# Idle products on TensorE, an earlier values' product and an earlier turn in a two-layer transformer kernel

## Chip, core and metric

The kernel runs on one core of one Trainium2 chip. The metric is the device time of one execution in microseconds (us); the kernel before has a median of 774.43 us.

## What is computed

The input is 8 sequences of 512 rows of 128 numbers. Four layers follow one another, each added to its input: attention with one head and a fixed mask; a gated mixture of 16 experts with a capacity; attention with one head without mask; and a last block with attention of 16 heads, a layer norm, one of four experts for each row and a second layer norm. The change lies in the last block:

```
x = x + _L0_attn_ref(_layernorm(x), ...)
x = x + _L0_ffn_ref(_layernorm(x), ...)
x = x + _L1_attn_ref(_layernorm(x), W_qkv)
x = x + _L1_ffn_ref(_layernorm(x), ...)

# _L1_ffn_ref: 16 heads of width 8, B = 8, T = 512
probs = softmax(q k' * 8 ** -0.5);  attn = (probs v) @ Wo + bo
x = _layer_norm(src + attn, ln1_g, ln1_b)
expert_idx = remainder(floor(x @ router_w + router_b), 4)
ff_out[row] = relu(x @ W1[e] + b1[e]) @ W2[e] + b2[e]   for the row's expert e
return _layer_norm(x + ff_out, ln2_g, ln2_b)
```

## The kernel before

Each engine runs its own program, written out in order; semaphores join them. TensorE's is `one_head_pe`, `first_pe` (16 experts), `one_head_pe` again, `heads_pe` and `second_pe` (the four experts). `keep_busy(to, width, times)` (L279) issues products of the identity with weights, f32, 128x128 by `width` columns, into a PSUM bank that nobody reads. The kernel before calls it at the start, at the end of the gates and before the second attention, and nowhere in the last block.

**Heads (`heads_pe`, L1031).** The 8 sequences have 4 groups of heads each, and each group takes 8 steps, so 256 steps `u`. `units(u)` (L954) lists what a step issues; the same list drives TensorE, ScalarE (`heads_act`) and VectorE (`heads_dve`). "S" is a piece of the scores (L1054, two f16 products 32x128 by 512) whose row maxima VectorE takes (L1274, over two banks, 128x1024); the negated maxima go back through a transposing DMA into `qs2`. "T" is a piece of the turned scores (L1065) that already holds the maxima, whose exponentials ScalarE takes (L1149). The mix (L1079, at the end of a step, `halves(u)`) multiplies the exponentials with the values in bank 7 (`MIX`). S runs LEAD = 13 steps ahead of T. In the 13 steps of lead, `u` from -13 to -1, only S pieces are issued, one a step, and at `u == 4 - LEAD` = -9 the product of the first values, ("V", 0, 0), L1107, 8 instructions, which ScalarE copies to `vh` (L1164).

**Rings.** S and some others ("RK", "BT", "WO") share a ring of two pairs of banks (0 and 1, 2 and 3): the n-th waits for `s_free` of the one two before it, which VectorE gives after its maxima. T, "xT", "Q", "K", "V" and "AT" share banks 4, 5 and 6, freed by ScalarE (`t_free`). Steps 3, 5, 8 and 10 of a sequence also hold the next sequence's "xT" (L1098), "Q" and "K" (L1102) and "V" (L1107).

**Key sums.** For each sequence ScalarE forms the router's key sums (`key_sums`, L1175, L1178, four activations with a sum) at step `key_step` of the next one, which is 26, or 20 for the last, so at `u` = 244. The last S piece, ("S", 31, 7), is issued at `u` = 242. Four steps after a key step "RK" may follow (L1008 to L1027, `rank_products`), small products that wait for VectorE's choice of experts (L1198 to L1204).

**Results' chain and the units (`second_pe`, L1544).** After the last mix ScalarE copies `MIX` to `otm` (L1173); TensorE transposes it (`results(0)`, `results(1)`, L1581), VectorE divides (L1704, L1705), TensorE transposes again (`turned_results`, L1588), ScalarE copies (L1643), TensorE multiplies with Wo (`outputs`, L1594). VectorE then takes the residual, the layer norm, the keys and the choice of expert of the last sequence (L1711 to L1740, L1198 to L1204), and TensorE the ranks (L1015 to L1027). Between them lie the U1 = 19 units of 256 rows each: `turn(u)` transposes the gathered rows (L1550), ScalarE copies them (`rows_copy`, L1617), `hidden(u)` (L1558, four products 128x128 by 256), ScalarE's relu (L1627), `outer(u)` (L1571, eight products 128x128 by 128). TensorE's order before is results(0), results(1), turned_results, turn(0), outputs, then for each `u` from 0: hidden(u), turn(u + 1), outer(u - 1), and after u = 1 the ranks. ScalarE's order is copy for outputs, rows_copy(0), and for each `u`: relu(u), rows_copy(u + 1), normal(u - 2). SP loads the rows and weights of the units; GpSimd scatters rows and results by indirect DMA.

Of the kernel before, what the change touches and what calls it, by code (L numbers as in the profile page):

```python
# [20 lines left out]
P = 128  # L21
B = 8
S = 512
# [9 lines left out]
PAIR = 2 * P  # L33
U1 = 19
# [11 lines left out]
G = 4  # L46
# [29 lines left out]
def build(nc, x_in, w_in, r_in, c_in, pack0_in, pack1_in, out):  # L76
# [5 lines left out]
    with ctx:  # L82
# [7 lines left out]
        bank = [psum[:, i * 512:(i + 1) * 512] for i in range(8)]  # L90
# [188 lines left out]
        def keep_busy(to, width, times):  # L279

            for _ in range(times):
                nc.tensor.matmul(to[:, 0:width], W("ident"), w_all[:, 0:width], start=True, stop=True)  # L282
# [661 lines left out]
        LEAD = 13  # L944
        STEPS = B * G * 8
# [6 lines left out]
        MIX = bank[7]  # L952

        def units(u):  # L954

            if u < 0:
                at = [("S", (u + LEAD) // 8, (u + LEAD) % 8)]
                if u == 4 - LEAD:
                    at.append(("V", 0, 0))
                return at  # L960
            if u >= STEPS:
                return []
            n, i = u // 8, u % 8
            b, g = n // G, n % G
            at = [("T", n, 2 * i)]
            if u + LEAD < STEPS:
                at.append(("S", (u + LEAD) // 8, (u + LEAD) % 8))
            at.append(("T", n, 2 * i + 1))
            if b + 1 < B:
                ahead = {(0, 3): "xT", (0, 5): "Q", (1, 0): "K", (1, 2): "V"}  # L970
                if (g, i) in ahead:
                    at.append((ahead[g, i], b + 1, 0))
            if b > 0:
                behind = {(0, 3): ("BT", 0), (0, 5): ("BT", 1), (0, 6): ("AT", 0), (0, 7): ("AT", 1),
                          (1, 0): ("WO", 0), (1, 2): ("WO", 1)}
                if (g, i) in behind:
                    at.append((behind[g, i][0], b - 1, behind[g, i][1]))
            if b in ROUND_OF and u % 32 == key_step(b) + 4:
                at.append(("RK", ROUND_OF[b], 0))
            return at  # L980
# [3 lines left out]
        def key_step(b):  # L984

            return 20 if b == B - 1 else 26
# [5 lines left out]
        def halves(u):  # L992

            m = (u - 3) // 2
            if m < 0 or m >= B * G * 4 or u < 3:
                return []
            if u % 2:
                return [(m, 0)] if m % 8 else []
            return [(m, 1)] if m % 8 else [(m, 0), (m, 1)]

        END = STEPS + 3
        T_NO, S_NO = {}, {}
# [28 lines left out]
        def heads_pe(pe):  # L1031
            s = M
# [97 lines left out]
            for u in range(-LEAD, END):  # L1130
                for unit in units(u):
                    do(unit)
                for m, half in halves(u):
                    mix(m, half)

# [408 lines left out]
        def second_pe(pe, s):  # L1544
            def turn(u):
                pe.wait_ge(s[f"g{u % NR}"], 16 * (u // NR + 1))
                if u >= 2:
                    pe.wait_ge(s["hb"], u - 1)
                for t in range(2):
                    ins = nc.tensor.transpose(bank[3 * (u % 2) + 1][:, t * P:(t + 1) * P], rg[:, u % NR, t, 0:D], W("ident"))  # L1550
                ins.then_inc(s["xT_ps"], 1)

            def hidden(u):
                pe.wait_ge(s["xT"], u + 1)
                pe.wait_ge(s[f"w{u % NX}"], 16 * (u // NX + 1))
                for c in range(HC):
                    w = slot_of(u)[:, c * P:(c + 1) * P]
                    ins = nc.tensor.matmul(bank[3 * (u % 2) + c // 2][:, (c % 2) * PAIR:(c % 2 + 1) * PAIR],  # L1558
                                           w, exT[:, u % 2, :], start=True, stop=True)
                    if c % 2:  # L1560
                        ins.then_inc(s["hb_ps" if c > 1 else "ha_ps"], 1)

            def outer(u):
                if u >= 2:
                    pe.wait_ge(s["yr"], u - 1)
                for t in range(2):
                    for c in range(HC):
                        if t == 0 and c % 2 == 0:
                            pe.wait_ge(s["hb" if c else "ha"], u + 1)
                        w = slot_of(u)[:, H + c * D:H + (c + 1) * D]  # L1570
                        ins = nc.tensor.matmul(bank[3 * (u % 2) + 2][:, t * D:(t + 1) * D],  # L1571
                                               hT[:, u % 2, c, t * P:(t + 1) * P], w,
                                               start=(c == 0), stop=(c == HC - 1))
                ins.then_inc(s["y_ps"], 1)

            def results(k):
                pe.wait_ge(M["otm"], 2 * B)
                for a in range(2):
                    for half in range(2):
                        at, t = 2 * a + half, 2 * k + a  # L1580
                        ins = nc.tensor.transpose(bank[6 + k][:, at * P:(at + 1) * P], otm[:, half, t * P:(t + 1) * P],  # L1581
                                                  W("ident"))
                ins.then_inc(Z["results_ps"], 1)

            def turned_results():
                pe.wait_ge(Z["results"], 2)
                for t in range(T):
                    ins = nc.tensor.transpose(bank[6][:, t * P:(t + 1) * P], ath[:, t, :], W("ident"))  # L1588
                ins.then_inc(Z["turned_ps"], 1)

            def outputs():
                pe.wait_ge(Z["turned"], 1)
                for t in range(T):
                    ins = nc.tensor.matmul(bank[7][:, t * P:(t + 1) * P], atT[:, t // 2, t % 2 * P:(t % 2 + 1) * P], W("oh"),  # L1594
                                           start=True, stop=True)
                ins.then_inc(Z["outputs_ps"], 1)

            pe.wait_ge(M["s_free"], len(S_NO))
            results(0)
            results(1)  # L1600
            turned_results()
            turn(0)
            outputs()
            for u in range(U1 + 1):
                if u < U1:
                    hidden(u)
                if u + 1 < U1:
                    turn(u + 1)
                if u >= 1:
                    outer(u - 1)  # L1610
                if u == 1:
                    rank_products(len(ROUNDS) - 1, bank[6]).then_inc(Z["ranks_ps"], 1)

        def second_act(act, s):
            def rows_copy(u):
                act.wait_ge(s["xT_ps"], u + 1)
                nc.scalar.copy(exT[:, u % 2, :], bank[3 * (u % 2) + 1][:, 0:PAIR]).then_inc(s["xT"], 1)  # L1617

            def relu(u):
                act.wait_ge(s[f"w{u % NX}"], 16 * (u // NX + 1))  # L1620
                if u >= 2:
                    act.wait_ge(s["y_ps"], u - 1)
                for c in range(HC):
                    if c % 2 == 0:
                        act.wait_ge(s["hb_ps" if c else "ha_ps"], u + 1)
                    at = H + HC * D + c
                    ins = nc.scalar.activation(hT[:, u % 2, c, :],  # L1627
                                               bank[3 * (u % 2) + c // 2][:, (c % 2) * PAIR:(c % 2 + 1) * PAIR],
                                               ACT.Relu, bias=slot_of(u)[:, at:at + 1])
                    if c % 2:  # L1630
                        ins.then_inc(s["hb" if c > 1 else "ha"], 1)

            def normal(u):
                act.wait_ge(s["nmr"], u + 1)
                if u >= 2:
                    act.wait_ge(s["yo"], u - 1)
                for t in range(2):
                    ins = nc.scalar.activation(yn[:, u % 2, t, :], yr[:, u % 2, t, :], ACT.Identity,
                                               bias=nmr[:, u % 2, t:t + 1], scale=rs1[:, u % 2, t:t + 1])
                ins.then_inc(s["yn"], 1)  # L1640

            act.wait_ge(Z["turned_ps"], 1)
            nc.scalar.copy(atT[:, :, :], bank3(6, 2, PAIR)).then_inc(Z["turned"], 1)  # L1643
            rows_copy(0)
            for u in range(U1 + 2):
                if u < U1:
                    relu(u)
                if u + 1 < U1:
                    rows_copy(u + 1)
                if u >= 2:  # L1650
                    normal(u - 2)
# [321 lines left out]
```

## Time and profile before

| | us |
|---|---|
| median of 3 runs | 774.43 |
| lowest, highest | 771.9, 778.91 |
| the profiled execution | 776.05 |
| its span, first to last instruction | 774.3 |

Busy in the span: TensorE 704.8 us (91%), VectorE 574.9 (74%), ScalarE 487.3 (63%), GpSimd 428.7 (55%). The mean granted clock of TensorE is 0.96 of full speed. How to read it: the profiled execution takes 1.75 us more than its span, which lies before the first and after the last instruction, and it is 1.62 us above the median of the runs. The ends of matmuls are modelled, so that two in a row seem to overlap; the distance from start to start is the safer measure. "[0.50 <-ACT ...]" behind a row is the idle time of the engine before it and what ended it. The stages of the last block are the lead (319 to 334 us), the heads (to 676), the results' chain (to 682), the units (to 757) and the last deliveries.

### The profile page before, as it was taken

How to read it: one execution, taken by the hardware profiler on the slowest of the kernel's cores; microseconds unless marked ns; L12 is line 12 of the kernel's file. 1: busy time of each engine (PE TensorE's matmuls, PEld its weight loads, DVE VectorE, ACT ScalarE, POOL GpSimd, SP SyncE). 2: the span in 40 equal slices, each digit the busy share in tenths (PEclk: the TensorE clock that was granted, in tenths of full speed). 3: DMA queues.
4: the chain of work that ended last, by engine and by line, in shares of the span. 5: the costliest groups of instructions: out<-in, count | busy, mean ns of one | idle time of the engine just before them, and what ended most of it. 6: DMA issues, size and time to landing. Idle time of an engine off the chain costs nothing.

```text
span 774.3 us, 15953 instructions
## 1 busy us (share of the span) xinstructions
PE 704.8 (91%) x5765; PEld 428.4 (55%) x5765; DVE 574.9 (74%) x1317; ACT 487.3 (63%) x1071; POOL 428.7 (55%) x502
## 2 busy tenths in 40 slices
PE   6999987899988999789999989999999989889991
PEld 3767666799846778523343424343343423379990
DVE  6578887233255764789989898989899899468762
ACT  2645544133124656359989888989789888846771
POOL 4366787600068865313183745868187845427874
PEclk9999999899999999869999999999899999999996
DMA  5899200187411001103040301313042321268850
GB/s 168 306 421 417 119 22 30 40 219 225 116 34 34 18 8 28 28 14 69 16 69 15 63 14 37 61 56 67 11 69 70 62 29 57 96 194 250 282 180 19
DMA packets 82158, 78.12 MB, mean 101 GB/s; under 512 B 54805, under 2 KB 72334, under 8 KB 79648
## 3 DMA queue, kind: packets, MB, share of 16 engines
q1 hardware_dynamic: 76992, 66.22, 30.0%
q0 software_dynamic: 4800, 9.82, 3.9%
q10 hardware_dynamic: 288, 1.06, 0.4%
q8 instruction: 46, 0.75, 0.4%
q14 instruction: 32, 0.26, 0.1%
HBM read 33.95 MB, written 31.68 MB: 85 GB/s over the span
## 4 chain that ended last, share of the span: by engine, by line
PE 52%; DVE 33%; issue 5%; POOL 4%; ACT 4%; DMA 1%; POOLq 0%; SPq 0%; DVEq 0%; ACTq 0%
DVE qrows L1274 26%; PE psum L373 6%; PE psum L1079 6%; PE psum L396 6%; PE psum L885 4%; PE psum L873 4%; PE psum L1065 3%; PE psum L383 3%; PE psum L1558 3%; PE psum L282 2%; ACT shared L1149 2%; PE psum L1571 2%; PE psum L1102 2%; PE psum L360 1%; PE psum L1107 1%
## 5 line engine op out<-in xcount | busy, mean ns | idle before, releaser
L1274 DVE TENSOR_REDUCE qrows<-psum 128x2 f16<-128x1024 f32 x256 | 296.1, 1223 | 15.8 <-PE psum L1054 14.5
L1149 ACT ACTIVATE shared<-psum 128x512 f32<-128x512 f32 x512 | 267.1, 602 | 46.9 <-PE psum L1065 44.4
L1079 PE MATMUL psum<-shared,vh 128*32 128x256 f32 x2048 | 164.5, 400 | 0.1
L1065 PE MATMUL psum<-qs,ks 32*128 32x512 f16 x512 | 143.4, 397 | 3.0 <-ACT shared L1149 3.0
L1054 PE MATMUL psum<-ks,qs 32*128 32x512 f16 x512 | 103.6, 405 | 12.3 <-DVE qrows L1274 11.4
L1065 PEld LDWEIGHTS psum<-qs,ks 32*128 32x128 f16 x512 | 41.8, 91 | 111.9 <-ACT shared L1149 70.7
L500 ACT ACTIVATE pr<-psum,nmax 128x512 f32<-128x512 f32 x64 | 44.1, 689 | 67.0 <-DVE nmax L623 65.5
L396 PEld LDWEIGHTS psum<-vv,pr 128*128 128x128 f32 x512 | 65.6, 192 | 21.2 <-issue 20.8
L1079 PEld LDWEIGHTS psum<-shared,vh 128*32 128x32 f32 x2048 | 42.8, 109 | 55.6 <-issue 40.4
L785 POOL DMA_INDIRECT x_rows<-expert_rows,slot_all x32 | 33.0, 1033 | 70.0 <-DMA expert_rows<-yo 61.4
L396 PE MATMUL psum<-vv,pr 128*128 128x128 f32 x512 | 67.7, 276 | 0.0
L1378 POOL TENSOR_TENSOR qT<-qT,r_all 128x512 f32<-128x512 f32 x7 | 8.9, 1267 | 98.6 <-ACT qT L1155 98.6
L623 DVE TENSOR_REDUCE nmax<-psum 128x1 f32<-128x512 f32 x64 | 43.3, 686 | 21.1 <-PE psum L373 20.9
L507 ACT COPY pr<-psum 128x512 f32<-128x512 f32 x64 | 37.7, 589 | 20.2 <-PE psum L383 20.0
L1780 POOL DMA_INDIRECT out<-yo,ids x38 | 39.1, 1030 | 13.0 <-issue 8.5
L1054 PEld LDWEIGHTS psum<-ks,qs 32*128 32x128 f16 x512 | 24.3, 91 | 37.5 <-DVE qrows L1274 23.8
L383 PE MATMUL psum<-w_all,pr 128*128 128x128 f32 x256 | 39.0, 275 | 3.4 <-ACT pr L500 3.4
L635 DVE SCALAR_TENSOR_TENSOR x_rows<-psum,rinv,x_rows 128x128 f32<-128x128 f32 x64 | 22.2, 350 | 26.2 <-PE psum L396 24.7
L1440 POOL DMA_INDIRECT slots<-x_rows,slot_all x28 | 27.7, 990 | 23.7 <-DVE slot_all L1216 16.0
L775 POOL DMA_INDIRECT slots<-x_rows,slot_all x32 | 31.8, 992 | 10.6 <-issue 8.6
L383 PEld LDWEIGHTS psum<-w_all,pr 128*128 128x128 f32 x256 | 30.5, 143 | 12.8 <-issue 8.2
L926 DVE TENSOR_SCALAR pr<-psum,shared 128x256 f32<-128x256 f32 x32 | 14.0, 479 | 30.1 <-PE psum L873 30.1
(276 smaller groups left out, 1326.4 us busy)
## 6 DMA issues: line engine op xcount, KB each, us to landing
slots<-rg SPq DMA_DIRECT2D x17, 1040.0 KB, 26.8
shared<-experts SPq DMA_DIRECT2D x30, 578.0 KB, 4.7
rg<-slots SPq DMA_DIRECT2D x19, 260.0 KB, 4.0
vh<-experts SPq DMA_DIRECT2D x5, 578.0 KB, 4.2
x_rows<-x SPq DMA_DIRECT2D x8, 256.0 KB, 2.8
slots<-rg SPq DMA_DIRECT2D x2, 1024.0 KB, 6.2
rg<-slots SPq DMA_DIRECT2D x16, 128.0 KB, 2.5
expert_rows<-yo SPq DMA_DIRECT2D x16, 128.0 KB, 4.2
```

The lines of the kernel that those rows point to most:

```text
L373: nc.tensor.matmul(bank[4 + t % 2][:, :], qT[:, t * P:(t + 1) * P], kT[:, :] if gated else xnT[:, :], start=True, stop=True).then_inc(s["s ...
L383: ins = nc.tensor.transpose(bank[6 + t % 2][:, c * P:(c + 1) * P], pr[:, t % 2, c * P:(c + 1) * P], W("ident"))
L396: ins = nc.tensor.matmul(bank[Z_BANK[t]][:, 0:D], prT[:, t % 2, c * P:(c + 1) * P], vv[:, c, :], start=(c == 0), stop=(c == T - 1))
L500: nc.scalar.activation(pr[:, t % 2, :], bank[4 + t % 2][:, :], ACT.Exp, bias=nmax[:, t:t + 1], accum_out=rsum[:, t:t + 1]).then_inc(s["p"], 1)
L507: nc.scalar.copy(prT[:, t % 2, :], bank[6 + t % 2][:, :]).then_inc(s["pt"], 1)
L623: nc.vector.tensor_reduce(nmax[:, t:t + 1], bank[4 + t % 2][:, :], AX, ALU.max, negate=True).then_inc(s["nmax"], 1)
L1054: ins = nc.tensor.matmul(bank[first + a], qs1[rows, par, g, t, :], ks[rows, par, g, :, :], start=True, stop=True)
L1065: nc.tensor.matmul(x, ks[rows, n // G % 2, n % G, c, :], qs2[rows, n % 2, :], start=True, stop=True).then_inc(s["t_full"], 1)
L1079: ins = nc.tensor.matmul(MIX[32 * j:32 * j + 32, part], vh[:, n // G % 2, at:at + 32], ptm[:, m % 4, j, part], start=(n % 2 == 0 and c == ...
L1149: ins = nc.scalar.activation(ptm[:, m % 4, k % 4, :], x, ACT.Exp, scale=SCALE_H)
L1274: return nc.vector.tensor_reduce(qrows[:, n // G % 2, n % G, t, 32 * j + 24:32 * j + 57:32], pair, AX, ALU.max, negate=True)
L1780: nc.gpsimd.indirect_dma_start(out=out, out_offset=bass.IndirectOffsetOnAxis(ap=ids[:, u % NI, t:t + 1], axis=0), in_=yo[:, u % NX, t, :], ...
```

## The change

1. In the lead the first values' product is issued at `u` = -12 (behind the second S piece) and no longer at -9.
2. In the steps -11 to -2, ten in all, TensorE issues one idle product of 256 columns into bank 7 after the step's S piece.
3. At `u` = 244, behind the step's T pieces and ahead of its mix, TensorE waits until the maxima of the last S piece are taken and issues three idle products of 256 columns into bank 1.
4. In the results' chain idle products go into bank 3: one of 256 columns before results(0), two of 256 after results(1), two of 128 after turn(0).
5. turn(1) is issued after outputs() and ahead of hidden(0), where it came behind hidden(0); ScalarE's rows_copy(1) comes right behind rows_copy(0) and ahead of relu(0). The later turns and copies stay where they were.

```diff
@@ units
-                if u == 4 - LEAD:
+                if u == 1 - LEAD:
                     at.append(("V", 0, 0))
@@ heads_pe
             for u in range(-LEAD, END):
                 for unit in units(u):
                     do(unit)
+                if 1 - LEAD < u < -1:
+                    keep_busy(MIX, PAIR, 1)
+                if u == STEPS - 32 + key_step(B - 1):
+                    pe.wait_ge(s["s_free"], S_NO["S", B * G - 1, 7] + 1)
+                    keep_busy(bank[1], PAIR, 3)
                 for m, half in halves(u):
                     mix(m, half)
@@ second_pe
             pe.wait_ge(M["s_free"], len(S_NO))
+            keep_busy(bank[3], PAIR, 1)
             results(0)
             results(1)
+            keep_busy(bank[3], PAIR, 2)
             turned_results()
             turn(0)
+            keep_busy(bank[3], P, 2)
             outputs()
+            turn(1)
             for u in range(U1 + 1):
                 if u < U1:
                     hidden(u)
-                if u + 1 < U1:
+                if 1 <= u < U1 - 1:
                     turn(u + 1)
                 if u >= 1:
                     outer(u - 1)
@@ second_act
             rows_copy(0)
+            rows_copy(1)
             for u in range(U1 + 2):
                 if u < U1:
                     relu(u)
-                if u + 1 < U1:
+                if 1 <= u < U1 - 1:
                     rows_copy(u + 1)
```

## Rows read from the trace of the kernel before

**Rows 1.** The page's part 4: shares of the span in the chain that ended last

```profile
PE 52%; DVE 33%; issue 5%; POOL 4%; ACT 4%; DMA 1%; POOLq 0%; SPq 0%; DVEq 0%; ACTq 0%
```

**Rows 2.** Windows from 321 to 345 us: stretch, length, busy (xinstructions), PEclk, DMA, GB/s

```profile
321.00:323.00 2.00, 0.39 (x2) 0.09 (x2) 2.00 (x3) 0.00 (x0) 1.93 (x1) 1.00 0.00 0
...
328.00:330.00 2.00, 0.84 (x4) 0.20 (x4) 2.00 (x3) 0.00 (x0) 0.00 (x0) 0.50 0.00 0
...
341.00:342.00 1.00, 1.00 (x16) 0.54 (x16) 0.94 (x2) 1.00 (x3) 0.00 (x0) 0.50 0.65 131
344.00:345.00 1.00, 1.00 (x14) 0.59 (x12) 0.73 (x1) 0.88 (x3) 0.00 (x0) 1.00 0.00 0
```

**Rows 3.** Timeline of the lead and the first steps: start, length, engine, line

```profile
321.74 4.62 DVE L1274 TENSOR_REDUCE qrows<-psum 128x2 f16<-128x1024 f32 x4
321.88 0.39 PE L1054 MATMUL psum<-ks,qs 32*128 32x512 f16 x2 [2.27 <-DVE qrows L1274]
...
324.68 2.08 PE L1107 MATMUL psum<-w_all,atT 128*128 128x128 f32 x8
...
327.34 14.97 DVE L1274 TENSOR_REDUCE qrows<-psum 128x2 f16<-128x1024 f32 x13 [0.99 <-PE psum L1054]
...
343.50 1.23 DVE L1274 TENSOR_REDUCE qrows<-psum 128x2 f16<-128x1024 f32 x1 [1.18 <-PE psum L1054]
...
350.88 1.16 PE L1107 MATMUL psum<-w_all,xnT 128*128 128x128 f32 x8
```

**Rows 4.** Timeline of TensorE in the units, 705 to 726 us

```profile
705.75 1.89 PE L1558 MATMUL psum<-exT,shared 128*128 128x256 f32 x8
707.48 0.38 PE L1550 MATMUL psum<-w_all,rg 128*128 128x128 f32 x2
...
717.76 1.99 PE L1558 MATMUL psum<-exT,shared 128*128 128x256 f32 x8 [0.31 <-ACT exT L1617]
...
721.60 1.89 PE L1558 MATMUL psum<-exT,shared 128*128 128x256 f32 x8
...
725.33 1.89 PE L1558 MATMUL psum<-exT,shared 128*128 128x256 f32 x8
```

**Rows 5.** Timeline around the last key sums

```profile
656.87 4.61 DVE L1274 TENSOR_REDUCE qrows<-psum 128x2 f16<-128x1024 f32 x4
...
661.89 1.07 PE L1079 MATMUL psum<-shared,vh 128*32 128x256 f32 x16
662.81 0.37 ACT L1178 ACTIVATE xg<-xg 128x128 f32<-128x128 f32 x1
...
663.98 4.07 ACT L1149 ACTIVATE shared<-psum 128x512 f32<-128x512 f32 x8
...
664.67 0.39 PE L1065 MATMUL psum<-qs,ks 32*128 32x512 f16 x1 [0.50 <-ACT shared L1149]
```

**Rows 6.** Timeline of the results' chain up to the last ranks

```profile
677.16 1.06 PE L1581 MATMUL psum<-w_all,otm 128*128 128x128 f32 x8 [0.80 <-ACT otm L1173]
...
679.49 0.66 PE L1588 MATMUL psum<-w_all,ath 128*128 128x128 f32 x4 [1.27 <-DVE ath L1705]
...
680.82 1.45 PE L1594 MATMUL psum<-w_all,atT 128*128 128x128 f32 x8 [0.46 <-ACT atT L1643]
...
682.07 3.32 PE L1558 MATMUL psum<-exT,vh 128*128 128x256 f32 x8
...
689.78 0.17 DVE L1204 TENSOR_TENSOR oh<-r_all,r_ef 128x16 f16<-128x16 f32 x1
...
690.41 0.17 PE L1015 MATMUL psum<-oh,c_all 128*128 128x16 f16 x1
```

**Rows 7.** Windows in the seventh sequence and in the first unit

```profile
635.00:636.00 1.00, 1.00 (x12) 0.20 (x8) 0.90 (x2) 0.60 (x2) 0.79 (x1) 0.50 0.00 0
682.00:684.00 2.00, 2.00 (x7) 1.64 (x6) 1.62 (x6) 0.00 (x0) 0.00 (x0) 0.50 1.01 319
```

**Rows 8.** Waits of TensorE in the heads: total, times, longest

```profile
PE psum L1015 <- DVE qrows L1274: 5.4, 3, 1.8
```

## The prediction

> **What bounds the kernel now.** I read the chain that ended last, then the granted clock by stretches, then the timeline at the four places that the change touches. The chain lies for 52% on TensorE and for 33% on VectorE [rows 1]. VectorE's share is the heads' row maxima. In the lead nothing else counts: four maxima in a row took 4.62 us and thirteen took 14.97, so 1.13 to 1.15 us each, while TensorE works 0.39 of 2 us [rows 2, 3]. What TensorE does in the lead is free as long as a score piece is there when VectorE wants it.
>
> The reader is to see two things in the lead. First, VectorE idles 0.99 us before the thirteen maxima: TensorE was in the values' product, 2.08 us from 324.68 [rows 3]. Second, the granted clock falls from 1.00 to 0.50 (from 2.4 to 1.2 GHz) after TensorE had been nearly idle around 322, is still 0.50 at 341 to 342, where TensorE is full, and is 1.00 at 344 [rows 2]. A second dip lies in the first unit: after the results' chain, in which TensorE waits 0.80, 1.27 and 0.46 us, the clock is 0.50 from 682 to 684, and hidden(0) takes 3.32 us [rows 6, 7]. Another hidden takes 1.73 from its start to the next turn (705.75 to 707.48), and a whole unit 3.73 (721.60 to 725.33) [rows 4].
>
> **Price of an idle product.** A hidden is four products of 128x128 by 256, f32, the shape of the wide idle product: 1.73 / 4 = 0.43 us at the full clock, twice that, 0.87, at the low one; 0.22 for 128 columns.
>
> **Values' product moved: -0.99.** At the new place it stands behind the second score piece, which needs no wait. At the full clock that shape takes 1.16 us (350.88) [rows 3]; begun at 319.6 it ends by 320.8, before TensorE wants the third piece at 321.88, which waits for VectorE. Even 2.08 us would just be covered. So VectorE's 0.99 us of idleness goes, and nothing takes its place. Bounds: 0 to 0.99 gained.
>
> **Ten idle products: -1.18.** At the full clock a step is a score of some 0.21 us and 0.43, so 0.64 in 1.13 us; VectorE's pace covers it. The maxima themselves don't get faster. What is gained comes later: with the low clock TensorE falls behind at steps 3 to 5, where the next sequence's turn, its queries and the first mix come together, and VectorE idles 1.18 us before 343.50 [rows 3]. Followed through at the full clock, the piece for that step comes just as VectorE gets free, so this wait goes, but the one after it stays, since the queries' products are long at any clock. Bounds from both sides: if the clock falls all the same, a score of 0.42 (0.84 us for two, rows 2) and an idle product of 0.87 make a step of 1.29, that is 0.16 more than VectorE's 1.13, 1.6 us lost in ten steps; the best is 1.5, by which the scores of steps 3 to 6 lie further apart in the timeline (338.81 to 345.12, 6.3 us) than their products would put them at the full clock (4.8). I take 1.18: TensorE now is over half busy in the lead where it was a fifth.
>
> **Key sums: +0.60.** The wait for the last maxima costs nothing, they end at 656.87 + 4.61 = 661.48 and the mix begins at 661.89. The three products take 1.30 us; behind them in TensorE's queue stand the mix and the next T pieces. ScalarE is in its key sums from 662.81 and wants a T piece at 663.98 [rows 5]. Before, that piece was issued at 662.9; now it comes at 661.89 + 1.30 + 1.01 = 664.20 and is complete some 0.39 later, so ScalarE waits 0.6. TensorE has one wait of 0.50 to give there, and from 664.67 it runs without a gap to the last mix. The clock was full in this stretch in this execution, so nothing is bought. Bounds: 0 to 1.30 lost; 0.60 by both engines' slack.
>
> **Results' chain: -0.75.** The idle products fit in the waits: 0.43 in 0.80 us; 0.87 from 678.22 to 679.09, before 679.49; 0.43 behind turn(0), before 680.82 [rows 6]. They cost nothing and should keep the clock. Then outputs takes 1.16 where it took 1.45: 0.29. hidden(0) gets 1.6 faster, but this doesn't come through: the ranks need VectorE's choice, made at 689.95, which hangs on outputs and not on the units. TensorE came to the ranks at 690.41, 0.46 late. So 0.29 + 0.46 = 0.75. For the same reason the turn(1) brought forward brings nothing by itself: it saves the wait for its copy ahead of hidden(1), and the time goes into the wait for the choice. Bounds: 0 to 1.6 gained.
>
> **What is late next: +1.00.** Between outputs and ranks TensorE has turn 0.22, hidden 1.73 twice, turn 0.22 and outer 1.79, sum 5.69; VectorE's way is 689.95 - 682.27 = 7.68. TensorE will wait 2.0 us at L1015. The trace has three such waits of 1.8 us each at this very line [rows 8], and the clock was low behind them, one of them at 635 to 636 [rows 7]. So I expect a low stretch as in hidden(0) now, 3.32 - 1.73 = 1.6 us, moved behind the ranks. The units after it have some slack: from 705.75 to 717.76 three units took 12.01 where 3 x 3.73 are 11.2 [rows 4], 0.8 of waits for VectorE and GpSimd, who are then ahead. I let 0.6 of the 1.6 go there. Bounds: 0 to 1.6.
>
> **Sum.** -0.99 - 1.18 + 0.60 - 0.75 + 1.00 = -1.32 us, all on the path: the heads are bound in turn by VectorE and TensorE, so what the lead gains passes through, and the last deliveries follow the last unit. The profiled execution, 776.05 us, would be 774.7 (span 773.0). It lies 1.62 us above the median; I take the difference from the median: 774.43 - 1.32 = 773.1.
>
> **The rivals.**
> - A, no low clock behind the ranks. For it: whether a wait of 2 us makes the clock fall may depend on when in the execution it comes, and before and behind it TensorE is full. Against it: three of three. Sum -2.32: 772.1.
> - B, the clock falls in the results' chain in spite of the products, most of whose neighbours are transposes. Then outputs stays as it was and the turn brought forward gives no more; TensorE still comes to the ranks on time (hidden(0) slow, but hidden(1) without its gap), 0.46 gained, the wait there is short and no new low stretch follows. -0.99 - 1.18 + 0.60 - 0.46 = -2.03: 772.4. The trace here can't tell: the chain's transposes are followed by a low clock, but its waits are there too. The Trainium skill, "TensorE: Matmul & The Clock Gate", Part 4, says that the full clock doesn't engage for transposes, which by itself speaks for B; no run here isolates it.
> - C, the other side. In the lead the clock falls as before and the idle products don't bring it back: ten steps of 1.29 us instead of 1.13. It decides from a low clock in all ten steps, and its price is 1.6 us in the lead, more than the 0.99 of the values' product. With the rest as in B: -0.99 + 1.6 + 0.60 - 0.46 = +0.75, 775.2. For it: a score's product uses 32 of the array's 128 rows [rows 3], and at 341 to 342 TensorE is full and the clock still low [rows 2]. Against it: idle products use the whole array, a step of 1.29 us would have no gap at all, and behind the full stretch at 341 the clock was back at 344 [rows 2].
> - D, the low stretches at the three earlier L1015 waits come or don't come at other steps, since all is shifted by 2 us. Nothing in the change does this, and it can add or take some 2 us.
>
> **How the numbers follow.** Forecast 0.35, A 0.22, B 0.16, C 0.12, D 0.15. The cases lie between 772 and 775; the three runs shown lie 7 us apart, D gives 2 us either way, and the unknown prices together 1.5 more, so the range is 769.0 to 776.5. A measurement of this kernel tells a change from none at about 1%, 7.7 us. No case reaches that: faster by more 0.05, within 0.92, slower by more 0.03.
>
> **What would show it right or wrong.** Right: VectorE's maxima in the lead in one row without the 0.99; granted clock 1.00 from 325 to 345; first mix some 2 us earlier; ScalarE idle about 0.6 us before 664; hidden(0) at 1.73 us; a wait of about 2 us before the last L1015, and 0.50 behind it. Wrong: a clock of 0.50 at 330 (C), the 1.18 still there, no wait at the key sums, or the last ranks not earlier relative to outputs. If the time moves by over 5 us, a mechanism that I don't have decides.

## The result and the profile after

The changed kernel takes 778.42 us (median of 20 runs, 773.39 to 782.42) where the kernel before takes 774.53 beside it (20 runs). The ratio is 1.0035, with a 95% interval from 1.0019 to 1.0051: slower by some 2.7 us by the ratio and by 3.9 by the medians. The forecast was 773.1, with a range up to 776.5. It was wrong in sign and by 5.3 us. The profiled execution took 778.21 us, its span 776.3.

In the rows below the line numbers of the changed kernels are a few higher than before: the maxima of L1274 stand at L1279, the hidden products of L1558 at L1563, and L282 is the idle product inside `keep_busy`. In a row of a window the third number from the end is the granted clock, 1.00 for 2.4 GHz and 0.50 for 1.2.

The timeline of the changed kernel in the lead, which answers to [rows 3]:

```profile
320.50 1.16 PE L1107 MATMUL psum<-w_all,atT 128*128 128x128 f32 x8
...
322.69 3.48 DVE L1279 TENSOR_REDUCE qrows<-psum 128x2 f16<-128x1024 f32 x3
322.84 0.39 PE L1054 MATMUL psum<-ks,qs 32*128 32x512 f16 x2 [1.19 <-DVE qrows L1279]
323.16 1.08 PE L282 MATMUL psum<-w_all 128*128 128x256 f32 x2
...
325.87 0.61 PE L1054 MATMUL psum<-ks,qs 32*128 32x512 f16 x2
326.41 1.22 PE L282 MATMUL psum<-w_all 128*128 128x256 f32 x2
...
327.56 0.61 PE L1054 MATMUL psum<-ks,qs 32*128 32x512 f16 x2
...
328.21 1.23 DVE L1279 TENSOR_REDUCE qrows<-psum 128x2 f16<-128x1024 f32 x1 [0.46 <-PE psum L1054]
...
339.39 0.85 PE L1054 MATMUL psum<-ks,qs 32*128 32x512 f16 x4
...
347.91 1.23 DVE L1279 TENSOR_REDUCE qrows<-psum 128x2 f16<-128x1024 f32 x1 [0.81 <-PE psum L1054]
```

The values' product at 320.50 is out of the way, as forecast, and VectorE's three maxima follow one another. But from 324 on a step lasts 1.69 us (325.87 to 327.56, and the same up to 339.39) and VectorE waits 0.46 us in each: the lead has become TensorE's. The product itself is 1.15 us from its start to the next score (326.41 to 327.56), not the 0.87 that I had taken for the low clock, and the score ahead of it is 0.54 (325.87 to 326.41), not 0.42. The view by windows shows the clock, and behind it stands the list of instructions of line 282 in 320 to 345 us (kind, count, min/median/max in ns):

```profile
322.00:323.00 1.00, 0.16 (x2) 0.09 (x2) 1.00 (x2) 0.28 (x1) 0.97 (x1) 1.00 0.00 0
324.00:340.00 16.00, 16.00 (x43) 5.69 (x43) 12.02 (x10) 0.00 (x0) 2.22 (x1) 0.50 0.04 8
328.00:329.00 1.00, 1.00 (x4) 0.50 (x2) 0.79 (x1) 0.00 (x0) 0.00 (x0) 0.50 0.00 0
...
346.00:347.00 1.00, 1.00 (x12) 0.39 (x8) 1.00 (x1) 0.91 (x2) 0.00 (x0) 0.50 0.56 114
348.00:349.00 1.00, 1.00 (x12) 0.88 (x15) 1.00 (x1) 0.99 (x3) 0.00 (x0) 1.00 0.00 0
```

```profile
L282 PEld LDWEIGHTS psum<-w_all x20: 186/288/338, 323.2 to 338.4; 128*128 128x128 f32 x20
L282 PE MATMUL psum<-w_all x20: 631/646/796, 323.2 to 338.8; 128*128 128x256 f32 x20
```

The clock falls at 323.3, where before it fell between 323.1 and 323.2, and stays low until 347.2 in spite of ten products that leave TensorE no idle time in the view. The reader is to see the two rows of line 282 together: the ten products are twenty matmuls with twenty loads, so each is two passes with a load of the f32 identity ahead of each. My reading, which no run isolates, is that in a lone product between two scores the first load has no neighbour to hide behind, and that in the units, where I took my price from [rows 4], it has.

The last key sums, the results' chain and the last ranks, answering to [rows 5, 6]:

```profile
663.75 1.56 PE L282 MATMUL psum<-w_all 128*128 128x256 f32 x6
...
665.24 1.07 PE L1079 MATMUL psum<-shared,vh 128*32 128x256 f32 x16
...
666.67 4.03 ACT L1154 ACTIVATE shared<-psum 128x512 f32<-128x512 f32 x8 [0.67 <-PE psum L1065]
...
682.07 0.66 PE L1593 MATMUL psum<-w_all,ath 128*128 128x128 f32 x4 [0.40 <-DVE ath L1715]
...
683.41 1.16 PE L1599 MATMUL psum<-w_all,atT 128*128 128x128 f32 x8
...
684.62 1.89 PE L1563 MATMUL psum<-exT,vh 128*128 128x256 f32 x8
...
692.47 0.18 PE L1015 MATMUL psum<-oh,c_all 128*128 128x16 f16 x1 [2.23 <-DVE oh L1209]
```

Read against before these rows give a ledger of this one execution. The first score starts 0.96 us later than before (320.17 against 319.21), ahead of anything changed. In the lead and the first steps 3.35 us are lost: the next sequence's values' product starts 35.02 us after the first score (355.19) where it was 31.67 [rows 3]. By the T piece ahead of the key sums the delay is down from 4.31 to 1.85 us, since none of the three low stretches that the trace of before has between 459 and 638 is in this one. The key sums add 0.79 (the last mix begins 1.85 late before them and 2.64 behind them: 676.78 against 674.14). The chain gives 0.58 back up to the ranks (692.47 against 690.41, 2.06). From there to the last hidden both take 61.1 us. So the profiled execution ends 2.0 us late; without the 0.96 from ahead of the change and with the 2.46 of the low stretches that it was spared it would be 3.5. Terms of a few tenths are not safe in such a ledger: the 31.67 us of before are 31.13 to 31.94 in the three other traces whose lead is unchanged.

### The profile page after: what moved, and what is told of

Same layout as the page of the kernel before. It is cut to its first block, busy times and chain, and to the rows that moved or that the text cites. A ratio compares the mean times of both kernels' runs of the same rounds, so it can differ in the third digit from the quotient of the medians.

```text
span 776.3 us, 16024 instructions
## 1 busy us (share of the span) xinstructions
PE 712.7 (92%) x5801; PEld 433.6 (56%) x5801; DVE 575.5 (74%) x1317; ACT 488.1 (63%) x1071; POOL 428.6 (55%) x502
## 3 DMA queue, kind: packets, MB, share of 16 engines
q10 hardware_dynamic: 288, 1.06, 0.4%
## 4 chain that ended last, share of the span: by engine, by line
PE 52%; DVE 33%; issue 5%; POOL 3%; DMA 3%; ACT 2%; SPq 1%; POOLq 0%; DVEq 0%; ACTq 0%
DVE qrows L1279 25%; PE psum L373 6%; PE psum L396 5%; PE psum L1079 5%; PE psum L282 4%; PE psum L885 4%; PE psum L873 4%; PE psum L1576 3%; PE psum L1065 3%; PE psum L1563 3%; PE psum L383 3%; PE psum L1102 2%; ACT shared L1154 2%; PE psum L1054 1%; PE psum L360 1%
## 5 line engine op out<-in xcount | busy, mean ns | idle before, releaser
L1279 DVE TENSOR_REDUCE qrows<-psum 128x2 f16<-128x1024 f32 x256 | 296.4, 1223 | 16.6 <-PE psum L1054 15.7
L1079 PE MATMUL psum<-shared,vh 128*32 128x256 f32 x2048 | 160.6, 392 | 0.1
L1054 PE MATMUL psum<-ks,qs 32*128 32x512 f16 x512 | 101.7, 397 | 7.2 <-DVE qrows L1279 5.7
L282 PE MATMUL psum<-w_all 128*128 128x256 f32 (+3 forms) x108 | 45.1, 566 | 3.9 <-DMA w_all<-weights 3.9
```

The lines of the kernel that those rows point to most:

```text
L1054: ins = nc.tensor.matmul(bank[first + a], qs1[rows, par, g, t, :], ks[rows, par, g, :, :], start=True, stop=True)
L1079: ins = nc.tensor.matmul(MIX[32 * j:32 * j + 32, part], vh[:, n // G % 2, at:at + 32], ptm[:, m % 4, j, part], start=(n % 2 == 0 and c == ...
L1279: return nc.vector.tensor_reduce(qrows[:, n // G % 2, n % G, t, 32 * j + 24:32 * j + 57:32], pair, AX, ALU.max, negate=True)
```

## The experiments

The theories: P (pace), the ten products set the pace of the lead at the low clock, and are the loss; against it K, the loss is in the key sums and the chain; later K2, that the key sums' products shorten a later low stretch, and T, that the turn brought forward only lengthens the wait at the last ranks. The changed kernel has 20 runs, lead_held 9, the others 12. Each ratio is to runs of the kernel before made beside it, whose medians lie between 773.90 and 774.89; so two versions are safer compared by their ratios than by their medians.

| kernel | median us | ratio | 95% interval |
|---|---|---|---|
| changed | 778.42 | 1.0035 | 1.0019 to 1.0051 |
| lead_undone | 773.70 | 0.9987 | 0.9960 to 1.0014 |
| v_alone | 773.54 | 0.9984 | 0.9962 to 1.0006 |
| keys_alone | 776.47 | 1.0018 | 0.9994 to 1.0042 |
| lead_alone | 776.22 | 1.0019 | 0.9998 to 1.0040 |
| v_and_chain | 774.09 | 0.9990 | 0.9967 to 1.0013 |
| chain_alone | 774.33 | 1.0013 | 0.9993 to 1.0033 |
| lead_from_first | 774.43 | 0.9992 | 0.9970 to 1.0014 |
| lead_f16 | 773.45 | 0.9985 | 0.9963 to 1.0007 |
| lead_narrow | 773.63 | 0.9995 | 0.9974 to 1.0015 |
| chain_no_turn | 773.11 | 0.9996 | 0.9985 to 1.0006 |
| v_chain_no_turn | 772.56 | 0.9987 | 0.9976 to 0.9998 |
| lead_held | 770.99 | 0.9971 | 0.9956 to 0.9987 |

Effects of 1 us are within most intervals; what tells them apart are the traces, and the times only bear out the large ones.

**The lead's products taken out of the changed kernel.**

```diff
-                if 1 - LEAD < u < -1:
-                    keep_busy(MIX, PAIR, 1)
```

> The changed kernel without the ten idle products of the lead; all else as changed. Theory P (pace): at the low clock the ten products stretch the lead's step from 1.13 to 1.69 us, 5.6 us in most executions, and they are the whole loss; without them the time is 5 to 6 us under the changed kernel's 778.4, so 772.5 to 773.5, and no single execution lies above 777.5 except by its other low stretches. Theory K (keys and chain): the lead's products are as good as free and the loss is in the last key sums and the chain; then the time stays at 777 to 779.

Measured 773.70, 4.7 us under the changed kernel (3.7 by the ratios), and all but one of its 12 runs at 776.3 or less. P, and against K: what is left of the change is no slower than before.

**The values' product alone.**

```diff
-                if u == 4 - LEAD:
+                if u == 1 - LEAD:
```

> The kernel before with the values' product moved behind the second score piece and nothing else. Both theories: VectorE's idle 0.99 us in the lead goes, 0.7 to 1.1 us faster than before (773.5), and VectorE's maxima of the lead stand in one row. If a wait took its place, 774.5.

Measured 773.54, ratio 0.9984, an interval that still holds no gain at all. The timeline of VectorE has the lead's maxima in one row, and the wait of 1.18 us behind it untouched:

```profile
321.49 19.48 DVE L1274 TENSOR_REDUCE qrows<-psum 128x2 f16<-128x1024 f32 x17
342.15 1.23 DVE L1274 TENSOR_REDUCE qrows<-psum 128x2 f16<-128x1024 f32 x1 [1.18 <-PE psum L1054]
```

The whole 0.99 us isn't seen further on. From the first score to the next sequence's values' product the four traces without the move (before, keys_alone, chain_alone, chain_no_turn) take 31.13 to 31.94 us, and five with it (v_alone, lead_undone, v_and_chain, lead_f16, v_chain_no_turn) 30.67 to 31.30, on average 0.6 less.

This trace shows one more thing, in the results' chain, where the kernel has no idle products:

```profile
674.40 1.06 PE L1581 MATMUL psum<-w_all,otm 128*128 128x128 f32 x8 [0.80 <-ACT otm L1173]
...
678.05 1.16 PE L1594 MATMUL psum<-w_all,atT 128*128 128x128 f32 x8 [0.46 <-ACT atT L1643]
...
687.11 0.18 PE L1015 MATMUL psum<-oh,c_all 128*128 128x16 f16 x1 [0.98 <-DVE oh L1204]
```

The same waits stand in the chain as before, and yet outputs takes 1.16 us and the clock is 1.00 from 674 to 690; lead_alone is like it. So the low clock behind the chain, on which a part of my forecast rests, comes in two of the four traces without the chain's products (before, keys_alone) and not in the other two.

**The key sums' products alone** (the wait and `keep_busy(bank[1], PAIR, 3)` as in the change, nothing else).

> The kernel before with the three idle products and their wait at the last key sums and nothing else. Theory P: ScalarE waits some 0.7 us for its next piece, 0.6 to 0.9 us slower than before, 775.2. Theory K: 2 us or more slower, 776.5.

Measured 776.47, which is the time that K gave, but 1.6 above the before beside it, between P's 0.6 to 0.9 and K's 2 or more, and with an interval that reaches 1. The trace prices the local part as in the changed kernel: 1.50 us from the first product to the mix, and ScalarE waits 0.68 where it did not wait. Its trace also has a low clock from 678 to 686, where before has one of half that length, and takes 17.39 us from the last mix to the ranks instead of 16.27: 1.1 us that don't come from the products' own time. Whether the products make that stretch more frequent or it is chance isn't shown.

**The lead's products alone, values' product where it was.**

```diff
+                if 1 - LEAD < u < -1:
+                    keep_busy(MIX, PAIR, 1)
```

> The kernel before with the ten idle products of the lead and nothing else; the values' product stays at step -9, so between the fourth and the tenth piece it stands in the same queue. Theory P: the clock is lost in nearly every execution here (TensorE is emptier in front of the first idle product than in the changed kernel), the step is 1.69 us and the time 4 to 6 us over before, 779 to 780.5. Theory K: within 1 us of before, 774 to 775.5.

Measured 776.22, all 12 runs between 774.7 and 777.5: a loss, but a third of what I expected. The timeline shows what I had missed:

```profile
324.29 2.08 PE L1107 MATMUL psum<-w_all,atT 128*128 128x128 f32 x8
...
327.80 15.19 DVE L1276 TENSOR_REDUCE qrows<-psum 128x2 f16<-128x1024 f32 x13 [2.17 <-PE psum L1054]
328.73 0.39 PE L1054 MATMUL psum<-ks,qs 32*128 32x512 f16 x2
329.05 0.70 PE L282 MATMUL psum<-w_all 128*128 128x256 f32 x2
329.68 0.39 PE L1054 MATMUL psum<-ks,qs 32*128 32x512 f16 x2
```

In this trace the clock, low since 321.7, comes back at 328.5, behind the values' product, real work without a gap between a score and an idle product. The changed kernel's ten steps have no such piece of work and the clock doesn't come back; that the piece is the cause is argued from these two traces. After that a step with an idle product takes 0.95 us (328.73 to 329.68), within VectorE's 1.13. Idle products fit at a full clock; it is at the low one that they can't be afforded. The clock then falls at 338.8, among T pieces without mix or idle product, and is low until 346.

**The results' chain and the turn alone** (parts 4 and 5 of the change).

> The kernel before with parts 4 and 5 only (idle products in the results' chain, turn(1) forward). My step: 0.75 us faster, 774.1; granted clock 1.00 from the chain to the ranks; a wait of about 2.2 us at the last ranks with no low clock behind it, as in the changed kernel. Rival: the wait of 2 us makes the clock fall in part of the executions, the median is that of before or 0.5 above it and the executions lie in two groups 1 to 1.6 us apart.

Measured 774.33, no gain. The first half of my step is there, the ranks 9.06 us after outputs starts instead of 9.59 (but v_alone has 9.06 without any product), and so is the rival:

```profile
686.82 0.18 PE L1015 MATMUL psum<-oh,c_all 128*128 128x16 f16 x1 [2.22 <-DVE oh L1204]
...
687.08 3.38 PE L1558 MATMUL psum<-exT,shared 128*128 128x256 f32 x8
```

```profile
688.00:690.00 2.00, 2.00 (x6) 1.56 (x6) 1.78 (x9) 0.84 (x2) 1.05 (x2) 0.50 0.25 89
```

A wait of 2.22 us, and behind it a hidden of 3.38 us at half the clock (the windows' row is of 688 to 690).

**Values' product and chain, without lead's and key sums' products.**

> The changed kernel without the idle products of the lead and of the last key sums: values' product moved, results' chain and turn as changed. Theory P adds the parts: -1.0 to -1.3 for the values' product and up to -0.75 for the chain, so 772.8 to 773.5 where before is 774.9, and the fastest of the versions so far. Rival K2 (the idle products of the key sums shorten a later low stretch): then it is no faster than the version that kept them, 773.7 or more.

Measured 774.09, over the 772.8 to 773.5 expected: not the fastest, and 0.4 above the version that kept the key sums' products, within noise. That is the outcome that K2 named. But its trace has the low clock behind the ranks, 687 to 691, which the trace of lead_undone hasn't, and such a stretch costs 0.5 to 0.7 us, as much as is missing. K2 is neither shown nor ruled out.

**Two more idle products at step -12.**

```diff
-                if 1 - LEAD < u < -1:
-                    keep_busy(MIX, PAIR, 1)
+                if -LEAD < u < -1:
+                    keep_busy(MIX, PAIR, 2 if u == 1 - LEAD else 1)
```

> The changed kernel with two more idle products at step -12, behind the values' product, where TensorE idled 1.19 us ahead of the first idle product. Theory P: this gap is why the clock falls at the start of the lead; with it filled the clock stays at 1.00 until the T pieces begin at about 335, a step of the lead takes 1.13 us or less, and the 5 us go: 773.4 to 774.5, with no second group of slow executions at 777 to 780. Rival: the scores themselves (32 rows of the array) let the clock fall whatever is in front of them; then the step is 1.69 us as in the changed kernel and the time 778 or more.

Measured 774.43, 4.0 us under the changed kernel with more work on TensorE, and none of the 12 runs above 775.6. The windows' view has the clock full through the lead and low where the T pieces come without a mix:

```profile
322.00:330.00 8.00, 7.11 (x31) 3.07 (x30) 7.97 (x11) 0.58 (x1) 4.42 (x2) 1.00 0.00 0
330.00:336.00 6.00, 4.90 (x23) 1.74 (x23) 6.00 (x7) 0.56 (x1) 0.00 (x0) 1.00 0.11 22
338.00:343.00 5.00, 4.75 (x32) 1.73 (x31) 4.77 (x5) 4.09 (x8) 0.00 (x0) 0.50 0.13 26
```

All 12 runs have a mean granted clock of 0.974 or more, where the changed kernel has 0.961 to 0.978. So with the gap filled the clock is held through the lead, and the rival, that scores let it fall whatever stands around them, falls. It is low from 337 on, and the wait of 1.18 us is still there.

**Cheaper products in the lead.**

```diff
-                    keep_busy(MIX, PAIR, 1)
+                    nc.tensor.matmul(MIX[:, 0:CTOT], C("ident"), c_all[:, :], start=True, stop=True)
```

> The changed kernel with f16 idle products of 384 columns in the lead instead of f32 ones of 256 columns: one pass instead of two, 0.32 us at the low clock, weights loaded in 0.1 us instead of twice 0.25. Theory P: what hurts is that score and idle product together last longer than VectorE's 1.13 us; here they fit (some 0.9 us), so the lead's step is 1.13 us at any clock and the time that of the version without idle products, 773.5 to 774.5; the clock stays low through the lead. Rival: any instruction between the scores costs its wait; then steps of 1.3 us or more and 776 or more.

Measured 773.45. The clock is low from 322 to 343 and the lead doesn't mind:

```profile
321.46 19.48 DVE L1279 TENSOR_REDUCE qrows<-psum 128x2 f16<-128x1024 f32 x17
...
323.28 0.50 PE L1134 MATMUL psum<-c_all 128*128 128x384 f16 x1
323.87 0.61 PE L1054 MATMUL psum<-ks,qs 32*128 32x512 f16 x2
```

The product is busy for 0.50 us, the next score follows 0.59 after its start, at VectorE's pace of 1.13 us a step, and the seventeen maxima are in one row. It is the length that hurts, not the presence.

**Half the columns.**

```diff
-                    keep_busy(MIX, PAIR, 1)
+                    keep_busy(MIX, P, 1)
```

> The changed kernel with 128 instead of 256 columns in each idle product of the lead. Theory P: at the low clock 128 f32 columns less are 0.43 us less, so the step is 1.69 - 0.43 = 1.26 us, 0.13 over VectorE's pace; the lead then loses 1.3 us instead of 5.6, 774 to 775.5, and the clock stays low. If the wait behind each product and not its length made the step, it stays near 1.69 us and the time near 778.

Measured 773.63. The step is 1.27 us, as worked out (326.07 to 327.34):

```profile
326.07 0.61 PE L1054 MATMUL psum<-ks,qs 32*128 32x512 f16 x2
326.61 0.80 PE L282 MATMUL psum<-w_all 128*128 128x128 f32 x2
327.34 0.61 PE L1054 MATMUL psum<-ks,qs 32*128 32x512 f16 x2
```

With 1.69 for 256 columns this gives 0.42 us for 128 columns and 0.31 us that a product costs whatever its width: the products' 0.73 and 1.15 us are 0.31 + 0.42 and 0.31 + 0.84. The 0.31 I take for the uncovered load, since the loads of the wide products have 0.29 as median in the changed kernel; no run isolates it. The seventeen maxima take 20.38 us here and 19.48 in lead_f16, so 0.9 us are lost in the trace; the median doesn't show them, it is under the 774 to 775.5 expected.

**The chain's products without the turn, and the same with the values' product.** The five idle products of part 4 in the kernel before; `turn(1)` and `rows_copy(1)` stay behind hidden(0).

> The kernel before with the idle products of the results' chain alone; turn(1) and its copy stay behind hidden(0). Theory T: the turn brought forward only lengthens the wait at the last ranks (2.2 us) and so brings a low clock behind it in part of the executions; without it the wait is 0.9 to 1.3 us, the ranks come as early after outputs, and the clock stays full: 0.75 to 1.2 us faster than before, and 0.3 to 1 us faster than with the turn (774.3). Rival: the turn brings something by itself; then this is slower than with the turn by up to 1 us.

> Values' product moved and the chain's idle products, nothing else. Theories P and T add up: -1.0 and -0.75 to -1.2, so 1.8 to 2.2 us under before, some 772.5; no low clock behind the last ranks.

Measured 773.11 and 772.56, 0.8 and 1.3 us under before, where 0.75 to 1.2 and 1.8 to 2.2 were expected; by its ratio, 0.9996, the first is no gain that can be told. The ranks come 9.05 us after outputs starts, as early as with the turn, the wait ahead of them is 0.98 us and the units run on at the full clock:

```profile
678.65 1.16 PE L1594 MATMUL psum<-w_all,atT 128*128 128x128 f32 x8
...
687.70 0.18 PE L1015 MATMUL psum<-oh,c_all 128*128 128x16 f16 x1 [0.98 <-DVE oh L1204]
...
687.97 1.97 PE L1558 MATMUL psum<-exT,shared 128*128 128x256 f32 x8
```

With the turn forward there are seven traces (the changed kernel among them), with a wait of 2.1 to 2.2 us each, and four have a low clock behind it. Without the turn and with a full clock up to the ranks there are five (these two, lead_held, v_alone, lead_alone), with 0.8 to 1.0 us, and none has. From the ranks to the last hidden the four take 61.6 to 61.8 us, the others 61.0 to 61.1. The first half of T is shown: the turn's time goes into a wait. That the longer wait brings the low clock, at 0.5 to 0.7 us in a part of the executions, is likely but not shown: four of seven against none of five can be chance in about one case of fourteen, and the times don't part the versions with and without the turn (1.0013, 0.9993 to 1.0033, against 0.9996, 0.9985 to 1.0006).

**The clock held through.**

```diff
+                if -LEAD < u < -1:
+                    keep_busy(MIX, PAIR, 2 if u == 1 - LEAD else 1)
+                elif -1 <= u < 3:
+                    keep_busy(MIX, P, 1)
```

with the values' product moved, the chain's products, no turn forward and nothing at the key sums.

> The same with idle products in the lead so placed that the clock never falls: two at step -12, one of 256 columns at -11 to -2 and one of 128 columns at -1 to 2, where T pieces without a mix let it fall at 337 to 344 in two traces. Theory P: granted clock 1.00 from 319 to 346, VectorE's wait of 1.18 us ahead of the queries' step goes, as in my forecast, and the time is 1 us under the version without idle products, 771.5. Rival: the wait is the mix's and not the clock's, it stays at about 1 us and the two versions are equal.

Measured 770.99, ratio 0.9971 (0.9956 to 0.9987): the version furthest below before, and so faster than both kernels. The clock is full from 319 to 346, and the 1.18 us are gone; the next wait of VectorE is 0.47:

```profile
328.80 12.53 DVE L1278 TENSOR_REDUCE qrows<-psum 128x2 f16<-128x1024 f32 x11
...
341.80 3.49 DVE L1278 TENSOR_REDUCE qrows<-psum 128x2 f16<-128x1024 f32 x3 [0.47 <-PE psum L1054]
```

```profile
322.00:330.00 8.00, 7.16 (x29) 2.73 (x28) 8.00 (x9) 0.00 (x0) 2.40 (x1) 1.00 0.00 0
330.00:338.00 8.00, 7.68 (x41) 3.34 (x41) 8.00 (x9) 4.37 (x9) 0.00 (x0) 1.00 0.08 16
338.00:346.00 8.00, 7.90 (x92) 3.92 (x95) 6.82 (x7) 6.80 (x14) 3.93 (x5) 1.00 0.09 18
```

From the first score to the next sequence's values' product this trace takes 28.74 us, 1.9 to 2.6 less than the five traces with the move alone. A held clock is worth more here than the 1.18 us that I forecast.

## Why the prediction was wrong, point by point

- **Ten idle products, -1.18: the step that failed.** It took the full clock for granted, on the ground that TensorE would be over half busy. In the profiled execution of the changed kernel TensorE stands still for 1.19 us ahead of the step of the first idle product, the clock falls at 323.3, just as that product begins, and ten lone products don't bring it back. The loss is nine steps of 1.69 instead of 1.13 us, 5.0 us in the trace. Rival C had this mechanism, and I gave it 0.12 and a price of 1.6 us. Its price was mis-sized by three: I priced the product by TensorE's streaming in a chain of products of the same kind (0.87 us at the low clock), where alone it takes 1.15, and the score by its busy time (0.42), where it takes 0.54, so the step is over VectorE's pace by 0.56 and not by 0.16. The same two errors stand in the step at the full clock, 0.95 us in lead_alone and not 0.64, but there 1.13 covers it. The wait of 1.18 us that I wanted to win does go when the clock is held (lead_held); in the changed kernel it is still 0.81.
- That the clock is sometimes held in the changed kernel is argued, not shown: of its 20 runs six have a mean granted clock of 0.976 to 0.978 and take 773.4 to 775.8 us, the other fourteen have 0.961 to 0.970 and take 776.4 to 782.4. Such a mean (0.979) is what the trace of lead_from_first has, in which the lead is at the full clock. The profile of the changed kernel is one of the fourteen.
- **Values' product, -0.99: right in mechanism.** The wait goes in every trace with the move. Its size isn't shown: 1.3 us in the medians of v_alone, with an interval from 3 us faster to 0.5 slower, and 0.6 on average in the traces up to the next values' product.
- **Key sums, +0.60: right in mechanism, a little small.** 0.67 us of ScalarE's waiting and 0.79 in all; the three products took 1.49 us (663.75 to 665.24), not 1.30, again, as I read it, for the first load.
- **Results' chain, -0.75: right for the execution that I read, too much for the median.** 0.58 from the last mix to the ranks in the changed kernel; outputs takes 1.16 us and hidden(0) 1.73 from its start to that of hidden(1), as forecast, and the idle products fit in the waits. Of the forecast 0.75 a part goes into VectorE's longer wait for GpSimd in the layer norm (0.50 us instead of 0.28), and the ranks still start 0.06 us behind the choice. But v_alone and lead_alone, without the products, keep the full clock too and take 15.73 and 15.58 us from the last mix to the ranks, the ten traces with them 15.3 to 15.7, before 16.27. The products gain only in executions in which the clock would have fallen, and I took one trace for the rule. Rival B, with the sentence from the Trainium skill ("TensorE: Matmul & The Clock Gate", Part 4) that the full clock doesn't engage for transposes, is not borne out: with idle products between them the transposes of the chain ran at the full clock in all ten traces that have these products, among them 1.09 us for eight at 679.72. Without any they did so as well, 1.06 us for eight at 674.40 in v_alone and at 677.16 before [rows 6], so the trace of before could tell this much. Whether transposes alone would bring a fallen clock back isn't shown.
- **The turn: right** that it brings nothing by itself.
- **The wait at the ranks, +1.00: half right.** The wait is 2.23 us where I had 2.0. The low clock behind it is absent in the changed kernel's trace, as rival A had it, and there in four traces of seven, where it costs 0.5 to 0.7 us net: of the 1.6 the units' slack takes more than the 0.6 that I allowed. My ground, three waits of 1.8 us at L1015 with a low clock behind each, was the luck of one trace, and here rival D comes in: all fourteen traces have these three waits, and the low clock follows 25 of the 42, three in the trace of before, none in that of the changed kernel, one to three in the others except chain_alone, which has none. So the wait alone doesn't decide whether the clock falls; the changed kernel's profiled execution was spared all three, 2.46 us.
- **The sum** with what was measured: -0.99 + 5.04 - 0.37 (the wait of 1.18 now 0.81; these three are 3.7 where the trace's lead lost 3.35) + 0.79 - 0.58 = +3.9 us. That this is the difference of the medians is in part luck: the terms are of one execution with the lead at the low clock, six of the twenty runs look as if they had it full, and the ledger of the same trace gives 3.5. The ratio's interval is 1.5 to 4.0 us. What is shown is that the one large term is the loss: without it (lead_undone, lead_f16) the time is no longer over before.

## What to carry to other kernels

An idle product is safe if it fits in the gap at the low clock as well as at the full one (lead_f16); one that fits at the full clock only needs the clock to be held from the first one on (lead_held), and costs in every step where it isn't. Price it from a lone product, not from a chain, and fill the gap ahead of the first one: here that decided more than the ten products behind it. Work brought forward ahead of a wait on another engine made the wait longer and nothing faster. And one trace isn't enough to count on a low stretch, or on its absence: look whether it comes back in a second execution.

## What the runs showed that I hadn't expected

TensorE at the low clock can show busy 16.00 of 16.00 us in the view and not get its clock back, as in the lead of the changed kernel from 324 to 340. In lead_alone it came back behind the values' product, eight instructions without a gap (2.08 us), with idle products on both sides of its scores. And the same products that cost 5 us at one place save 1.6 us in the medians (770.99 against 772.56 without any in the lead) when two more stand ahead of them and four narrow ones behind.
